# Row statistics and features inside both expert mixtures, uneven chunks, and two low-half subtractions on other engines

**Profiler page.** One profiled execution on the slowest core, in us unless ns is written; L12 is line 12 of the kernel. 1 busy time (PEld: TensorE's weight loads), 2 busy tenths in 40 slices (PEclk: granted clock), 3 DMA queues, 4 the chain that ended last, 5 costly groups with the idle time before them and its releaser, 6 DMA issues. The chain is left out here.

```text
span 1772.3 us, 24867 instructions
## 1 busy us (share of the span) xinstructions
PE 1295.6 (73%) x7424; PEld 1136.5 (64%) x7424; DVE 1119.2 (63%) x2935; ACT 907.1 (51%) x1551; POOL 829.7 (47%) x834
## 2 busy tenths in 40 slices
PE   2699994346756620589899669989955349999967
PEld 2699994335545520468788558889944248888847
DVE  6688875664646628633311497778776567777744
ACT  2699882115656624322222576666622117777746
POOL 0498862777777774210000010122005777777761
PEclk9799995558989975799999899999965559999988
DMA  5799501544656626011010699900013546878837
GB/s 194 169 252 248 124 2 37 168 129 133 192 155 195 195 69 194 30 36 36 24 53 19 147 249 248 194 1 1 1 45 120 202 173 212 258 253 258 254 123 271
DMA packets 243796, 250.96 MB, mean 142 GB/s; under 512 B 18400, under 2 KB 213728, under 8 KB 238048
## 3 DMA queue, kind: packets, MB, share of 16 engines
q1 hardware_dynamic: 224224, 207.59, 44.7%
q0 software_dynamic: 19456, 41.98, 6.6%
HBM read 125.18 MB, written 124.34 MB: 141 GB/s over the span
## 5 line engine op out<-in xcount | busy, mean ns | idle before, releaser
L1337 POOL DMA_INDIRECT rows_out<-L1ex_back,L1ex_to x156 | 158.3, 1015 | 50.8 <-issue 47.7
L1337 POOL DMA_INDIRECT rows_out<-L0ex_back,L0ex_to x156 | 155.6, 997 | 47.6 <-issue 46.1
L984 POOL CAST ls_w_hi<-ls_raw 128x256 fp32r<-128x256 f32 (+1 forms) x10 | 6.4, 636 | 351.0 <-DMA ls_raw<-in_WhhT 232.3
L402 POOL TENSOR_TENSOR att_e<-att_e,att_q 128x1024 f32<-128x1024 f32 x64 | 150.6, 2373 | 32.1 <-ACT att_e L460 32.1
L1330 POOL DMA_INDIRECT rows_in<-L1ex_made,L1ex_pos x128 | 131.0, 1023 | 57.1 <-issue 38.7
L1330 POOL DMA_INDIRECT rows_in<-L0ex_made,L0ex_pos x128 | 125.9, 984 | 58.1 <-issue 38.7
L1509 ACT ACTIVATE L1ex_u<-L1ex_ps,L1ex_wt 128x512 f32<-128x512 f32 x156 | 107.4, 689 | 59.0 <-PE L1ex_ps L1413 51.7
L1413 PE MATMUL L1ex_ps<-L1ex_x_hi,L1ex_wt 128*128 128x512 f32 x312 | 130.8, 421 | 4.6 <-DVE L1ex_x_lo L1668 3.7
L1084 PE MATMUL ls_ps<-gc_y_hi,ls_w_hi 128*128 128x344 f32 (+2 forms) x334 | 112.0, 335 | 28.6 <-ACT ls_go L1017 19.9
L1676 DVE TENSOR_TENSOR L1ex_u_lo<-L1ex_u,L1ex_u_hi 128x512 fp32r<-128x512 f32 x156 | 108.4, 695 | 35.5 <-ACT L1ex_u_hi L1511 30.1
L510 PE MATMUL att_ps<-att_Wh,att_pT 128*128 128x129 f32 x1024 | 126.6, 277 | 2.7 <-ACT att_pT L479 2.7
(11 more groups left out here) (343 smaller groups left out, 3955.4 us busy)
## 6 DMA issues: line engine op xcount, KB each, us to landing
rows_in<-unused_row SPq DMA_DIRECT2D x16, 4224.0 KB, 40.2
L1ex_wt<-split_weights SPq DMA_DIRECT2D x39, 1028.0 KB, 6.8
L0ex_wt<-split_weights SPq DMA_DIRECT2D x39, 516.0 KB
L0ex_rows<-rows_in SPq DMA_DIRECT2D x39, 264.0 KB, 3.0
L1ex_rows<-rows_in SPq DMA_DIRECT2D x39, 264.0 KB, 3.6
L0ex_made<-rows_out SPq DMA_DIRECT2D x16, 512.0 KB, 7.8
gc_adj<-in_adjT SPq DMA_DIRECT2D x16, 512.0 KB, 3.8
split_weights<-L1ex_wt SPq DMA_DIRECT2D x8, 1024.0 KB, 7.7
```

The lines of the kernel that those rows point to most:

```text
L402: pool.tensor_tensor(e[i % NE][:, :], e[i % NE][:, :], q[i % NQ][:, :], ALU.add).then_inc(s["e_ready"], 1)
L984: pool.tensor_copy(w_hi[w][:, cols], raw[w][:, cols]).then_inc(s["next_hi"], 1)
L1337: pool.indirect_dma_start(d.made[:, :], bass.IndirectOffsetOnAxis(to[j % NY][:, k:k + 1], 0), back[:, j % NY, k * P:(k + 1) * P], None).th ...
```

**Starting point.**

| what | before |
|---|---|
| median of 3 runs | 1773.24 us (1771.11 to 1776.96) |
| profiled execution | 1774.06 us, span 1772.3 us |
| PE, DVE, ACT, POOL busy | 1295.6, 1119.2, 907.1, 829.7 us |
| indirect DMAs of mixture 1: sending, sending back | 128 x 1023 ns, 156 x 1015 ns |
| chain of waits that ended last | PE 11%, POOL 9%, issue 3%, all of it in mixture 1 |
| stretch 270 to 298 us, before the first send of mixture 0 | granted clock 0.53 |
| stretch 1294 to 1344 us, before the first send of mixture 1 | granted clock 0.55, PE busy 28.53 us |
| stretch 994 to 1294 us, recurrent stage | DVE 238.22, ACT 200.13, POOL 35.59, PE 263.39 us busy |
| stretch 710 to 764 us, map of the graph stage | DVE 35.15, ACT 19.59, POOL 20.55, PE 27.94 us busy |

**Task.**

```python
x = x + graph_attention(layernorm(x), adj)          # 8 graphs of 1024 nodes, 128 features
# mixture 0: 8 experts, best two of each row, 128 -> 256 -> 128, gelu
x = x + moe(layernorm(x), Wr, br, W1, b1, W2, b2)
# two graph convolutions, then windows of length 1..4
h = relu(adj @ (x @ Wg0 + bg0)); h = relu(adj @ (h @ Wg1 + bg1))
for p in 1, 2, 3, 4:                                 # LSTM over windows of p nodes
    h[:, idx] = lstm_last(windows(h, p))
x = x + h
# mixture 1: 8 experts, best two of each row, 128 -> 512 -> 128, relu
x = x + moe(layernorm(x), Wg, bg, W1, b1, W2, b2)
```

**Change tried.**

- Both mixtures make the row statistics inside their routing: mixture 0 for chunk 0, for chunks 1 and 2, and for the rest; mixture 1 chunk by chunk, where VectorE also adds the features that TensorE turns. The separate blocks and one clearing block are gone.
- The chunks have 8, 8, 16, 16 and 16 tiles. TensorE takes the groups in pairs, two transposes and then two sets of scores. The counts of chunk 0 are made right after its own scores. The softmax is made once for all tiles, at the end.
- The expert weights are split in eight pieces, not four, two in each of the first four chunks.
- The buffers of mixture 1 lie in the memory of the recurrent stage.
- In the map ahead of the convolutions the low half goes from GpSimd to VectorE; in the recurrent stage the low half of windows of length 1 goes from VectorE to GpSimd.

```diff
-                    rounds(dve, GROUPS, 2, body)
-
-                @block.gpsimd
-                def _(pool):
-                    pool.sem_inc(s["lo_ready"], 2)
-                    flat = [v[:, :, :].rearrange("p b n -> p (b n)") for v in y0]
-                    for g in range(GROUPS):
-                        pool.wait_ge(s["hi_ready"], done(g))
-                        at = slice((g // 2 + 1) * SLOT + g % 2 * GN, (g // 2 + 1) * SLOT + (g % 2 + 1) * GN)
-                        pool.tensor_tensor(flat[1][:, at], y[g % 2][:, :], flat[0][:, at].bitcast(F32), ALU.subtract).then_inc(s["lo_ready"], 1)
+                        if wanted(3):
+                            dve.wait_ge(s["hi_ready"], done(g - 3))
+                            at = half_graph(g - 3, was)
+                            dve.tensor_tensor(flat[1][:, at], y[was][:, :], flat[0][:, at].bitcast(F32), ALU.subtract).then_inc(s["lo_ready"], 1)
+
+                    rounds(dve, GROUPS, 3, body)
...
-def add_features(c, f):
...
-            stage_row_stats(c, "norm3", False)
+            stage_mixture(c, c.scratch[1], f, y0)
...
+            for n in range(SHARES[2]):
+                split_share(2, n)
+            for i in range(3 * B // 2):
+                for t in plan[1, i][0]:
+                    z, n = q[t.par], width(t)
+                    pool.wait_ge(z["hi_ready"], t.splits + 1)
+                    pool.tensor_tensor(goal(h[1], t), as_goal(state[t.par][:, 0:n], t), goal(h[0], t).bitcast(F32), ALU.subtract).then_inc(z["lo_ready"], 1)
...
+                if t.p <= 2 and t.splits:
+                    dve.wait_ge(z["lo_ready"], t.splits)
...
-                dve.wait_ge(z["hi_ready"], t.splits + 1)
-                dve.tensor_tensor(lo, made, hi.bitcast(F32), ALU.subtract).then_inc(z["lo_ready"], 1)
+                if t.p > 1:
+                    dve.wait_ge(z["hi_ready"], t.splits + 1)
+                    dve.tensor_tensor(lo, made, hi.bitcast(F32), ALU.subtract).then_inc(z["lo_ready"], 1)
...
-    CT = 8
-    CHUNKS = TILES // CT
-    PER = CT // GT
+    SIZES = [8, 8] + [16] * (TILES // 16 - 1)
+    CHUNKS = len(SIZES)
+    STARTS = [sum(SIZES[:n]) for n in range(CHUNKS + 1)]
+    CT = max(SIZES)
...
+    PARTS = [(32, 0, sure(32)), (48, sure(32), sure(48)), (TILES, sure(48), SLOTS)]
+    SENT_FIRST = 48
...
+    STATISTICS = [(0, 1), (1, 3), (3, CHUNKS)] if affine else [(n, n + 1) for n in range(CHUNKS)]
+    ROUNDS = 2 if affine else 1
...
+        if split is None:
+            wt = sbs("wt", [P, d.WCOLS], F32R, n=NW)
+            x_hi, x_lo = sbs("x_hi", [P, GN], F32R), sbs("x_lo", [P, GN], F32R)
+            u_hi, u_lo = sbs("u_hi", [P, HC, GN], F32R), sbs("u_lo", [P, HC, GN], F32R)
+            u, y = sbs("u", [P, GN], n=UB), sbs("y", [P, GN])
+        else:
+            turned_from = f[:, :, :].rearrange("p b n -> p (b n)")
+            u, y = ([turned_from[:, (at + i) * GN:(at + i + 1) * GN] for i in range(n)] for at, n in ((0, UB), (UB, 2)))
+            of_weights, of_states = (v[:, :, :].rearrange("p b n -> p (b n)") for v in split)
+            wt = [of_weights[:, i * d.WCOLS:(i + 1) * d.WCOLS] for i in range(NW)]
+            x_hi = [of_weights[:, NW * d.WCOLS + i * GN:NW * d.WCOLS + (i + 1) * GN] for i in range(2)]
+            u_hi, u_lo = ([of_states[:, (2 * k + i) * HC * GN:(2 * k + i + 1) * HC * GN].rearrange("p (h n) -> p h n", h=HC) for i in range(2)] for k in range(2))
+            x_lo = [of_states[:, 4 * HC * GN + i * GN:4 * HC * GN + (i + 1) * GN] for i in range(2)]
         x32 = sbs("x32", [P, GN]) if affine else None
...
-        HALF = E // 2
+        SOME = E // 4
+        PIECES = 2 * E // SOME
...
             def send(t):
-                if t % CT == 0:
-                    pool.wait_ge(s["placed"], t // CT + 1)
+                if t in STARTS:
+                    pool.wait_ge(s["placed"], chunk_of[t] + 1)
...
+            def turn_features(g):
+                if g >= 2:
+                    pe.wait_ge(s["f_added"], g - 1)
+                for k in range(GT):
+                    at = g % 2 * GN + k * P
+                    m = pe.transpose(ps[:, F_BANK + g % 2, k * P:(k + 1) * P], f[:, g // 2, at:at + P], c.ident[:, :])
+                m.then_inc(s["f_turned"], 1)
+
...
+                    for g in groups(n) if f is not None else ():
+                        turn_features(g)
+                    for first in groups(n)[0::2]:
+                        for g in (first, first + 1):
+                            transposes(g)
+                        for g in (first, first + 1):
+                            logits(g)
+                if n == 0:
+                    prefix(0)
+                elif n > 1:
                     prefix(n - 1)
...
+            def statistics(i):
+
+                begins, ending = STATISTICS[i]
+                cols = slice(STARTS[begins], STARTS[ending])
+                if not affine:
+                    for g in range(STARTS[begins] // GT, STARTS[ending] // GT):
+                        xg = c.x[:, g * GN:(g + 1) * GN]
+                        dve.wait_ge(s["f_turned"], g + 1)
+                        dve.tensor_tensor(xg, ps[:, F_BANK + g % 2, :], xg, ALU.add).then_inc(s["f_added"], 1)
+                    dve.wait_ge(s["f_added"], STARTS[ending] // GT)
+                    for t in range(STARTS[begins], STARTS[ending]):
+                        last = tile_stats(dve, c, t)
+                    step(last)
+                me, mo, qe, qo = (c.halves[:, cols, j] for j in (1, 4, 2, 5))
+
+                def root(instruction):
+                    instruction.then_inc(s["spread"], 1)
+                    spreads[0] += 1
+                    dve.wait_ge(s["deviation"], spreads[0])
+
+                dve.tensor_tensor(mean2[:, cols], me, mo, ALU.add)
+                dve.tensor_tensor(half[:, cols], me, mo, ALU.subtract)
+                step(dve.tensor_tensor(m2[:, cols], qe, qo, ALU.add))
+                dve.tensor_scalar(c.mean[:, cols], mean2[:, cols], 0.5, None, ALU.mult)
+                step(dve.scalar_tensor_tensor(sq[:, cols], half[:, cols], 0.25, half[:, cols], ALU.mult, ALU.mult))
+                step(dve.scalar_tensor_tensor(var[:, cols], m2[:, cols], 1.0 / P, sq[:, cols], ALU.mult, ALU.add))
+                root(dve.tensor_scalar(v2[:, cols], var[:, cols], EPS, None, ALU.add))
+                step(dve.reciprocal(c.rstd[:, cols], sd[:, cols]))
+                if ROUNDS == 2:
+                    step(dve.tensor_tensor(sq[:, cols], var[:, cols], c.rstd[:, cols], ALU.mult))
+                    step(dve.tensor_tensor(m2[:, cols], sq[:, cols], c.rstd[:, cols], ALU.mult))
+                    root(dve.tensor_scalar(v2[:, cols], m2[:, cols], EPS, None, ALU.add))
+                    step(dve.reciprocal(half[:, cols], sd[:, cols]))
+                    step(dve.tensor_tensor(c.rstd[:, cols], c.rstd[:, cols], half[:, cols], ALU.mult))
+
...
+            def begin_chunk(n):
+                for i, (begins, _) in enumerate(STATISTICS):
+                    if begins == n:
+                        statistics(i)
+                for g in groups(n):
+                    normalise(g)
+
+            begin_chunk(0)
             dve.wait_ge(s["constants"], 1)
-            for g in range(PER):
-                normalise(g)
             for n in range(CHUNKS):
-                if n + 1 < CHUNKS:
-                    for g in range((n + 1) * PER, (n + 2) * PER):
-                        normalise(g)
+                if 0 < n < CHUNKS - 1:
+                    begin_chunk(n + 1)
                 choose(n)
                 position(n)
-                weigh(n)
-                for part, (chunks, _, _) in enumerate(PARTS):
-                    if chunks == n + 1:
+                if n == 0:
+                    begin_chunk(1)
+                for part, (tiles, _, _) in enumerate(PARTS):
+                    if tiles == STARTS[n + 1]:
                         list_slots(part)
-                if n in (1, 3):
-                    split_lo(n - 1)
-                    split_lo(n)
+                if 2 * n < PIECES:
+                    split_lo(2 * n)
+                    split_lo(2 * n + 1)
...
             stage_attention(c)
-            stage_row_stats(c, "norm1", True)
-        recycle_semaphores(nc)
-        with taking_statistics(c, "mixture0"):
+            recycle_semaphores(nc)
             stage_mixture(c, c.scratch[0])
             recycle_semaphores(nc)
...
-        recycle_semaphores(nc)
-        stage_mixture(c, c.scratch[1])
```

More of the change, by code:

```diff
@@ L1132, in stage_mixture @@
     HC = H // P
-    CT = 8
-    CHUNKS = TILES // CT
-    PER = CT // GT
+    SIZES = [8, 8] + [16] * (TILES // 16 - 1)
+    CHUNKS = len(SIZES)
+    STARTS = [sum(SIZES[:n]) for n in range(CHUNKS + 1)]
+    CT = max(SIZES)
+    chunk_of = [next(n for n in range(CHUNKS) if t < STARTS[n + 1]) for t in range(TILES)]
     FULL = d.REGION // SLOT_ROWS
@@ L1139, in stage_mixture, with sure, groups @@
     L = f"L{d.layer}ex"
```

(94 more changed lines are left out.)

108 lines of the change are left out of this document (54 added, 54 removed).

**Forecast.** GpSimd's gapless sends, then TensorE's slots, were taken to bound the end, so the first send moves it. Mixture 1 -19, mixture 0 -9, recurrent stage -9, map +4 sum to -33 us: 1740 us, range 1726 to 1757.

**Effect.** Run time went down by 0.99%.

| | before | changed |
|---|---|---|
| median | 1775.1 us (1771.11 to 1777.63) | 1757.16 us (1754.13 to 1760.19) |
| ratio | | 0.9901, 95% interval 0.9874 to 0.9928 |
| profiled span | 1772.3 us | 1755.4 us |
| PE, DVE, ACT, POOL busy | 1295.6, 1119.2, 907.1, 829.7 us | 1281.2, 1104.1, 908.4, 837.6 us |

What follows compares the result with a forecast made beforehand.

Steps and rivals of the forecast that it cites:

- mixture 1, to its last send: Mixture 1's routing: first send 28 us earlier, 7 given back at chunk 1 and perhaps 2 at chunk 2, net 19 us gained.
- First sends: GpSimd's first send: in mixture 1 near 1315, 28 us earlier; in mixture 0 from 298.95 to about 289.
- What mixture 1 gives back: Mixture 1: chunk 0 gives 20 us of DMAs, VectorE needs some 27 before chunk 1; 7 us lost, chunk 2 perhaps 2.
- Mixture 0: Mixture 0's routing: statistics and first normalisation beside GpSimd's constants, counts sooner, second chunk just in time; net 9 us gained.
- The first send moves the end: Both mixtures: GpSimd sends without a gap, each 1.26 us, so the first send moves the end unless GpSimd waits for later chunks.
- The weight pieces and the slots: Mixture 1, slower case: late chunks, weight pieces finished later hold slots back by 20 us, about 1790 us; chance of slower 0.02.
- Recurrent stage: Length 1 windows: 24 subtractions run on GpSimd beside VectorE, ScalarE bounds a pair at about 3.7 for 4.6 us; 9 us gained.
- Map: Ahead of the convolutions: from GpSimd's pace, 1.27 busy and 0.76 idle a group, to VectorE's with 0.7 more; 4 us lost.

**Why the prediction was right in its direction and wrong in its size.**

To place a chunk of tiles is to work out where each of its rows goes; only then can GpSimd send them. The main cause of the gain is mixture 1. Its statistics and features now run chunk by chunk inside the routing, so its last chunk is placed at 1424.3 instead of 1449.2 us, and TensorE begins the 39 slots (512 sorted rows each, which go through an expert) at 1432.7 instead of 1454.4 us. The last send back comes 15.9 us sooner, of 16.9 us by which the whole span is shorter; 4.3 of these came in from the stages ahead, so 11.7 us arose in mixture 1 itself. The two moved subtractions are the smaller part: with both put back the kernel still took 1766.02 us where before took 1782.49 us on the same chip (ratio 0.9909, against 0.9901 for the whole change). That the gain in mixture 1 comes from the statistics and not from the other changes to its routing is read from the traces; chunks of 8 tiles throughout kept a ratio of 0.991, and the statistics were not moved back alone.

| term of the sum | forecast | traces |
|---|---|---|
| mixture 0, to its last send | -9 | 0.0 |
| map ahead of the convolutions | +4 | -1.8 |
| convolutions, unchanged | none | -1.5 |
| recurrent stage | -9 | -1.0 |
| mixture 1, to its last send | -19 | -11.7 |
| behind the last send | none | -1.0 |

The direction was right, and mixture 1 is the largest term, as forecast. Three gains were too large by 9, 8 and 7 us, and the map's error of 6 us the other way hid a part of that by luck.

- **First sends.** The forecast moved the first send of mixture 1 by 28 us and that of mixture 0 by about 10, by taking all but one chunk's work from ahead of it. Right: in mixture 1 it was 33.0 us, of which 4.3 came from the stages ahead, and in mixture 0 11.2 us.
- **What mixture 1 gives back.** This step failed. Forecast was that VectorE needs some 27 us to the place of chunk 1 and GpSimd waits 7 us, and 2 us for chunk 2. It took 35.4 us from the place of chunk 0 to that of chunk 1, and the waits were 13.4 and 8.7 us. Less VectorE's two waits for TensorE the 35.4 us are 27.6, so its own work was sized rightly; the sum took TensorE and ScalarE as ready. But the counts from which chunk 1 is placed stand behind four groups of chunk 2 in TensorE's program (4.6 us of wait), the features of chunk 2 behind chunk 1's scores (3.2 us), and the statistics of chunk 3, which VectorE makes ahead of choosing chunk 2, behind two weight pieces on ScalarE (4.5 us). With every chunk placed before the next is begun, the waits of mixture 1 fell from 22.1 to 1.7 us and the kernel took 1741.37 us, 0.9758 of before; its span was 14.2 us shorter than the changed kernel's, 12.9 of them in mixture 1.
- **Mixture 0.** Forecast was 9 us gained, with chunk 1 just in time. Measured was nothing: its last send came at 665.87 for 665.83 us. Chunks 1 and 2 made GpSimd wait 9.3 us, and its sends took 284.0 us for 281.5. Two steps failed: that chunk 1 comes just in time, and that a send always takes 1.26 us. With the weight pieces split late the two waits were 2.0 us and the last send came at 658.28 us. With every chunk placed before the next is begun the waits were gone too, but the sends took 289.8 us and the last one came at 665.15. So the pieces or the order, taken out alone, end the waits, and the length of the sends, whose cause is open, can undo the gain.
- **The first send moves the end.** In mixture 0 GpSimd waits for nothing but placed chunks, so its last send is the first one plus these waits and the sends themselves. In mixture 1 this step failed. When the first send there was held for 35 us, the kernel took only 11.3 us more (1770.47 for 1759.2 us; 15.3 us in the two traces). A second stream ends there: TensorE's slots. In three traces (before, the late pieces, chunks of 8 tiles) the last send came 267.5 us after TensorE's first slot product, whether that came at 1445.8, 1449.8 or 1454.4 us. Of the 33.0 us at the first send 21.7 reached the first slot product, and 5.8 of these were lost behind it, where TensorE has one wait of 3.2 us for rows still being sent.
- **The weight pieces and the slots.** That weight pieces finished later would hold the slots back was forecast as the way to a slower kernel, with 20 us, and left out of the sum. It happened on a small scale: the rows of the first slot were read 8.6 us after the stores of the last two pieces began, and the first slot product followed the last place by 8.4 us, before by 5.2. With all pieces split at the last two chunks it came at 1449.84 instead of 1432.72 us, and the kernel took 0.9962 of before.
- **Recurrent stage.** Forecast was 9 us, with a pair of steps at 3.7 us; it gained 1.0 (302.5 to 301.6 us). This step failed: the forecast took VectorE's other operations at their old length. GpSimd took 1330 ns for the subtraction that cost VectorE 783, and VectorE's own operations got longer while it ran. The groups by line of 1003 to 1049 us, before and then changed, for the same two operations on VectorE:

```profile
L1038 DVE TENSOR_TENSOR ls_cell<-ls_gi,ls_gc 128x348 f32<-128x348 f32 x13 | 6.4, 513 | 0.0
...
L1061 DVE CAST gc_y_hi<-ls_state 128x348 fp32r<-128x348 f32 x13 | 6.2, 478 | 0.4
```

```profile
L960 POOL TENSOR_TENSOR gc_y_lo<-ls_state,gc_y_hi 128x348 fp32r<-128x348 f32 x14 | 18.6, 1330 | 12.7 <-DVE gc_y_hi L1036 12.7
L1011 DVE TENSOR_TENSOR ls_cell<-ls_gi,ls_gc 128x348 f32<-128x348 f32 x14 | 13.5, 979 | 0.0
...
L1036 DVE CAST gc_y_hi<-ls_state 128x348 fp32r<-128x348 f32 x14 | 12.1, 862 | 0.5
```

  A pair of steps has two of each: 2 x (979 - 513 + 862 - 478) = 1.7 us more, for 2 x 783 = 1.6 us taken off. The pair stayed at 4.4 us for 4.6. The Trainium skill, "GPSIMD Engine Reference", section "Specifications", says that GpSimd shares VectorE's SBUF interfaces and contends with instructions of two SBUF inputs or in a two-port mode; the trace agrees, 979 ns for 513 in the operation with two inputs. The copy has one input (862 ns for 478); whether it ran in a two-port mode the trace doesn't show.
- **Map.** Forecast was 4 us lost; it gained 1.8. The forecast took 2.03 us a group as GpSimd's pace, from one place late in the stage. By VectorE's additions (the 16 groups of the map) the first five before the change, from 728.18 to 738.35 us, came 2.54 us apart, and only the later ones about 2.07. On VectorE all came 2.23 us apart, slower than the late pace and faster than the early one. With both moved subtractions put back they came 2.54 us apart through nearly the whole stage, and it ended 5.3 us later than changed (768.67 for 763.36). Why GpSimd's version has two paces is open. VectorE's operations were shorter with GpSimd idle here too: four normalisations took 1.11 us for 1.50 to 1.58, which is 0.4 us a group against 0.68 for the subtraction added.

**What to carry to other kernels.**

When work is moved into a pipeline of chunks to start its consumer sooner, count how long the first chunk feeds the consumer, and compare it with the whole time to the second chunk on all engines in their program order, not with the busy time of one. Place a chunk before the next is begun, and keep loads that may be late out of the queue of an engine that a chunk needs. Before a start is said to move the end one for one, look for the second stream that ends near it: here TensorE's slots began when the last chunk was placed or the last weight piece stored, whichever came last, and not with the first send.

**What had not been expected of the hardware.**

- An elementwise operation moved to GpSimd slowed VectorE's own: 513 to 979 ns and 478 to 862 ns for 128x348 elements, while the operation of the step that starts before GpSimd's subtraction stayed at 512 ns.
- The sends of one mixture (284 indirect DMAs) took 281.5 to 289.8 us of GpSimd in the traces of the kernel before, of the changed one and of the one with every chunk placed before the next is begun, with the same number of DMAs. In mixture 0 the last of these had no wait left and still gained only 0.7 us at the last send (665.15), since its sends took 289.8 us. What makes them longer is open.
